# Softplus behind the four values, and exponential and logarithm pair by pair, in a gated convolution kernel

## What was changed

In the first three batches ScalarE's order becomes exponential and logarithm of the first pair, then exponential and logarithm of the second pair; before it was both exponentials, then both logarithms. VectorE no longer puts one softplus behind each of the first two values of a batch; the softplus of a batch's second pair are done behind the fourth absolute value of the next batch, together with those of that batch's first pair.

```diff
                 if b < BATCHES - 1:
                     for m in range(b * BATCH, (b + 1) * BATCH, PAIR):
                         exp_negative(m)
-                    for m in range(b * BATCH, (b + 1) * BATCH, PAIR):
                         log_one(m)
...
-                if m % BATCH == BATCH - 1 and m < CHUNKS - 1:
-                    for k in range(PAIR):
-                        softplus(m - BATCH + 1 + k)
-                if BATCH <= m < CHUNKS - BATCH and m % BATCH < BATCH - PAIR:
-                    softplus(m - BATCH + PAIR)
-            for m in range(CHUNKS - BATCH - PAIR, CHUNKS - BATCH):
-                softplus(m)
+                if m % BATCH == BATCH - 1:
+                    for k in range(max(m - BATCH + 1 - PAIR, 0), min(m - BATCH + 1 + PAIR, CHUNKS - BATCH)):
+                        softplus(k)
```

## What the kernel has to compute

```python
gate_B = sigmoid(conv(gate_B_kernel, x))
b_t = conv(B_kernel, x) * gate_B
log_values = log_z + log(softplus(b_t) + EPS)      # then a scan of T = 8 equal steps
h = exp(scan(...)[-1])                             # = F0 * (softplus(b_t) + EPS), except at the corner
x = x + h @ W_out + b_out
x = x + moe(layernorm(x))                          # 8 experts, top 2
```

## Where the time went without the edit

| | |
|---|---|
| time, median of 3 runs | 266.48 us (265.77 to 267.41) |
| profiled execution: its time / span of its slowest core | 265.94 / 264.4 us |
| TensorE matmul busy | 210.8 us (80%) |
| VectorE busy | 218.7 us (83%) |
| ScalarE busy | 202.7 us (77%) |
| GpSimd busy | 171.0 us (65%) |
| convolution matmuls (L1386) | 43.6 us, idle before them 1.4 us |
| sigmoids (L819) | 10.6 us, idle before them 11.5 us |
| values (L1154) | 11.9 us, idle before them 6.0 us |

### One profiled run, no edit

The page is one execution under the profiler, slowest core; times in us unless marked ns, Lnnn a source line. Parts: engine busy times, 40 slices in busy tenths (PEclk is TensorE's granted clock), DMA queues, the critical chain, the costliest instruction groups (busy, mean ns, idle before and its releaser), DMA issues.

```text
span 264.4 us, 8126 instructions; the slowest of 8 cores (263.0 to 264.4 us)
## 1 busy us (share of the span) xinstructions
PE 210.8 (80%) x1962; PEld 145.0 (55%) x1962; DVE 218.7 (83%) x901; ACT 202.7 (77%) x543; POOL 171.0 (65%) x364
## 2 busy tenths in 40 slices
PE   0005764977999999899889999999999987777881
PEld 0002222436999999376766666766666644433440
DVE  2788999788767573876889999999999999989775
ACT  1299979865277888658979989999989988766672
POOL 8943111637999963602326787797787787787883
PEclk9999999599999999999999999999999999999999
DMA  6936611386656761594000110111100111110012
GB/s 131 289 122 174 167 27 25 33 224 177 173 167 187 201 202 52 149 306 183 1 4 1 43 41 4 41 46 40 43 29 15 41 41 43 40 43 12 31 42 79
DMA packets 16642, 24.27 MB, mean 92 GB/s; under 512 B 7318, under 2 KB 8020, under 8 KB 16595
## 3 DMA queue, kind: packets, MB, share of 16 engines
q1 hardware_dynamic: 16595, 23.74, 31.2%
HBM read 19.01 MB, written 4.72 MB: 90 GB/s over the span
## 4 chain that ended last, share of the span: by engine, by line
PE 37%; DVE 30%; issue 18%; ACT 6%; DMA 3%; POOL 2%; DVEq 1%; SPq 1%; ACTq 0%; POOLq 0%
PE PS L1464 7%; PE PS L1466 6%; PE PS L1465 6%; DVE work L1284 6%; DVE stats L1045 4%; DVE work L1154 4%; PE PS L1418 4%; DMA hs<-xb 3%; PE PS L1427 2%; PE PS L1386 2%; PE PS L1400 2%; DVE XN L1094 1%; PE PS L1353 1%; PE PS L1354 1%; DVE stats L1213 1%
## 5 line engine op out<-in xcount | busy, mean ns | idle before, releaser
L895 ACT ACTIVATE work<-PS,wsel 128x128 f32<-128x128 f32 x256 | 79.3, 384 | 13.9 <-PE PS L1466 13.7
L1284 DVE SCALAR_TENSOR_TENSOR work<-PS,wsel,work 128x128 f32<-128x128 f32 x192 | 65.2, 340 | 8.4 <-PE PS L1466 2.0
L1464 PE MATMUL PS<-weh,XN 128*128 128x384 f16 (+1 forms) x128 | 44.9, 351 | 10.1 <-DVE work L1284 5.0
L1466 PE MATMUL PS<-weh,XN 128*128 128x384 f16 (+1 forms) x128 | 45.0, 352 | 0.0
L1465 PE MATMUL PS<-wel,XN 128*128 128x384 f16 (+1 forms) x128 | 45.0, 351 | 0.0
L1386 PE MATMUL PS<-toep,XN 128*128 128x112 f16 x768 | 43.6, 220 | 1.4 <-DVE XN L1094 1.4
L1386 PEld LDWEIGHTS PS<-toep,XN 128*128 128x128 f16 x768 | 43.3, 98 | 1.6 <-issue 1.6
L680 POOL TENSOR_TENSOR work<-work 128x512 f32<-128x512 f32 x31 | 39.5, 1275 | 3.2 <-ACT work L895 3.2
L913 ACT ACTIVATE work<-XN,nmr,rstd 128x127 f32<-128x127 f32 x64 | 28.8, 530 | 0.0
L1464 PEld LDWEIGHTS PS<-weh,XN 128*128 128x128 f16 x128 | 12.4, 97 | 28.6 <-issue 23.8
L1353 PE MATMUL PS<-XN,perm 128*128 128x512 f16 x36 | 18.6, 516 | 11.7 <-DVE XN L1089 8.4
(11 more groups left out here) (158 smaller groups left out, 541.0 us busy)
## 6 DMA issues: line engine op xcount, KB each, us to landing
toep<-tap_table SPq DMA_DIRECT2D x64, 128.0 KB, 3.2
hs<-xb SPq DMA_DIRECT2D x9, 512.0 KB, 6.1
XN<-xt SPq DMA_DIRECT2D x8, 512.0 KB, 10.3
y<-work SPq DMA_DIRECT2D x15, 256.0 KB, 2.0
tap_table<-work SPq DMA_DIRECT2D x32, 16.0 KB
raw<-expert_w SPq DMA_DIRECT2D x1, 448.0 KB
wlast<-expert_w SPq DMA_DIRECT2D x1, 448.0 KB, 4.7
hs<-xb SPq DMA_DIRECT2D x1, 320.0 KB, 3.7
```

The costliest lines, as they stand in the source:

```text
L895: ins = a.activation(ys[:, r, e * C:(e + 1) * C], PY[2 * (r % 2) + 1][:, e * C:(e + 1) * C], ACT.Copy, scale=wsel[:, n % TD, r, DV + e:DV ...
L1284: v.scalar_tensor_tensor(out=acc[:, n % OD, r], in0=PY[2 * (r % 2)][:, e * C:(e + 1) * C], scalar=wsel[:, n % TD, r, e:e + 1], in1=acc[:, ...
L1464: p.matmul(bank, hi, wh[s], start=True, stop=False)
L1466: ins = p.matmul(bank, lo, wh[s], start=False, stop=True)
```

## Measured

New time over old: 0.9967, so close to no change.

| | before | after |
|---|---|---|
| median, 20 runs each | 266.05 us | 265.57 us |
| ratio of the times, 95% interval | | 0.9967 (0.9952 to 0.9982) |
| span of the profiled execution's slowest core | 264.4 us (core 2) | 264.2 us (core 0) |
| values: idle before them | 6.0 us | 9.8 us |
| sigmoids: idle before them | 11.5 us | 14.4 us |

The change gains 0.33%, 0.9 us of 266 (0.5 to 1.3). The ratio leaves out the disturbed runs, two of each kernel at 282 us or more, which the medians take in; the medians stand 0.5 us apart.

What follows compares the result with a forecast made beforehand. The prediction took the convolution stage's round between ScalarE and VectorE as what the change shortens, with everything behind the first transpose moving along: 266.5 - 1.2 = 265.3 us, range 263.8 to 266.9.

Steps and rivals of the forecast that it cites:

- The first logarithm fills that idle time: ScalarE, third batch: the logarithm fills the 1.51 us idle ahead of the second exponential, about 0.1 us behind its own exponential.
- the forecast 1.2: ScalarE, third batch: the four functions end 1.2 us earlier, and the kernel's end moves by the same.
- The four softplus that VectorE now does in a row fall into its idle time: VectorE, convolution stage: the four softplus, 3 us, fall into idle time before the next sigmoid.
- The second batch's gain isn't added: Second batch: gains 0.6 us, not added because its last sigmoid is bound by TensorE.
- the first batch loses under 0.1: First batch: has no such idle time on ScalarE to fill and loses under 0.1 us.
- 1.2 us fits into the wait of the first transpose for VectorE: First transpose of h: waited 1.45 us on VectorE behind filler matmuls, so it and the later pipeline start 1.2 us earlier.
- TensorE runs without a gap until 106.2 us: Convolution stage: TensorE has no gap until 106.2 us; behind it the batches go round between ScalarE and VectorE.
- The way to the other side: Projection and expert pipeline gives the 1.2 us back and two extra latencies per batch stay: 266.9 us; no chance of its own.

## Review

### Why the prediction was right

The prediction said 265.3 us, from a gain of 1.2; measured were 265.57 us and a ratio of 0.9967 (0.9952 to 0.9982), 0.9 us. The main cause of the outcome: the idle time of ScalarE ahead of the second exponential of a batch, 1.2 to 1.5 us in the third batch on five of the eight cores, is gone, and the first transpose of h starts 1.0 to 1.4 us earlier, counted from the first convolution matmul, on cores that nothing disturbs. How much of it reaches the time is set by TensorE's waits for taps (the convolution's weights, which come chunk by chunk in DMA loads); the old order hid these waits and the new one doesn't. That the forecast time came within 0.3 us is in part luck: it was counted from 266.5, the median of the first three runs. Counted from 266.05, the median of 20, the same 1.2 us give 264.85, 0.7 under the measured median.

- *The first logarithm fills that idle time, and starts 0.1 us behind the end of its own exponential.* It did: from the first exponential to the next table load it was 5.54 us and became 4.32, the forecast 1.2. With VectorE's order changed alone, where each function is followed by one that doesn't need its result, it took 3.92. The Trainium skill, ScalarE: Activation LUTs, section What ACT_TABLE_LOAD costs, says that back-to-back activations overlap by about 93 ns; the trace agrees: independent ones of 1.06 us start 0.96 apart, and one behind its own exponential 1.15.
- *The four softplus that VectorE now does in a row fall into its idle time.* They did, with 2.65 us of it left before the next value.
- *The second batch's gain isn't added, since its last sigmoid waits for TensorE; the first batch loses under 0.1.* Both as seen: the four functions of the second batch took 0.6 us less (4.32 where it was 4.96), its last sigmoid still waited 1.34 us for TensorE, and those of the first batch took 4.32 in place of 4.26.
- *1.2 us fits into the wait of the first transpose for VectorE, and from there the pipeline moves as a whole.* The wait went from 1.45 to 0.35 us, and from the transpose to the end it is 151.5 to 151.9 us on every core of both kernels.
- *TensorE runs without a gap until 106.2 us.* This step failed. It was read from one core and held for all. On three of the eight cores of the kernel before, TensorE waits 0.2 to 0.6 us at a time for the taps of a chunk, and so it does on four of the changed one, up to 1.0 us. Before, that cost nothing: with tap loads of a quarter of their bytes (the rest of the taps stay those of four chunks before) the old order stayed where it was (ratio 0.9993, 50.4 to 50.7 us from the first convolution matmul to the first transpose on all cores). After, the transpose stands 15.74 us behind the start of the third batch's last sigmoid on every core, and this sigmoid waits for TensorE's chunk, so each late tap up to there goes in: with the small loads the changed kernel came to 0.9951 and all its cores to 49.2 us from the first convolution matmul to the transpose, 1.3 less than before. That is the forecast 1.2; with whole loads the mean core gained 0.98 us and lost 0.4 to the taps.
- *The way to the other side, that the projection and the experts give the gain back.* They didn't; what was lost was lost ahead of them.

What the prediction didn't see: half of the change would have done. ScalarE's order alone gave the mean core 0.90 us, VectorE's alone 1.16, both together 0.98. They close the same idle time, so they don't add up, and a logarithm behind its own exponential costs 0.4 us that VectorE's regrouping alone doesn't pay (with small tap loads 48.7 to 49.0 us from the first convolution matmul to the transpose against 49.2 to 49.3, and ratios of 0.9928 and 0.9951, whose intervals overlap). Whether that is worth keeping can't be seen in the time with whole loads: there the slowest of eight cores sets it, and VectorE's half alone came to 0.9987 (0.9961 to 1.0013).

What makes the taps late is open in part. The traces of the five runs with whole loads (both kernels, the changed one twice, and each half alone) have 26 waits of 0.2 us or more for a chunk's taps. In each the matmuls start 0.24 to 0.34 us after the last of the chunk's four loads has landed. That load took 3.2 to 7.3 us, and in all but two cases it had been issued only 3.2 to 5.0 us before TensorE was ready for the chunk. Its buffer was free earlier: on core 0 of the changed kernel, ahead of a wait of 0.51 us, it was issued at 88.94, 4.4 us after the buffer came free. The queue issues these loads one after another, 0.64 us apart in the median, and some issues stretch to 2 us and more. So the queue of loads runs with little lead; what stretches single issues and landings no run here shows.

### What to carry to other kernels

When two engines hand a batch back and forth, look at what stands in the queue ahead of the result the other waits for: moving pieces of 0.78 us behind it closed the waiting engine's idle time as well as giving that engine other work, and doing both paid once. Read the chain on all cores, not on the slowest one: where a stretch takes the same on every core (50.4 to 50.7 us here) while the stream of one engine in it varies, slack is taking up that engine's disturbances, and removing the slack puts them into the time. With eight cores and the slowest one counted, compare the mean core as well: here it showed a gain for each half of the change, where the interval of the time took in 1.

### What the runs showed of the hardware

- In the convolution stage, tap loads of 128 KB landed after 2.4 to 7.3 us, with a median of 2.9 to 3.5 and the latest at 4.1 to 7.3 from core to core; a quarter of the bytes brought the median to 2.1 to 2.4 and the latest to 3.2 to 4.1. TensorE waits for the latest ones, and where a load was issued late a landing of 3.2 us was enough for a wait.
- With VectorE's order alone and small loads the first transpose starts with no idle time behind the 22 filler matmuls that TensorE does between the convolution and the transpose (4.85 us from their start): were ScalarE and VectorE faster still, the transpose would wait for those fillers.
- A change of ScalarE's function table took 1.28 us, and 1.31 from the end of the last sigmoid of the third batch (96.30 + 0.69) to the start of the exponential (98.30) on core 2 of the changed kernel. The Trainium skill, ScalarE: Activation LUTs, section What ACT_TABLE_LOAD costs, has 1283 ns for the load, which agrees, and about 1380 ns of drain beside it, which this trace doesn't show; here the measurement decides.
